# First attention of a two-block layer: key scores on 32-row strips, value matmuls 512 columns wide, one unrolled pipeline per batch

## The edit

KM, its clearing, its DMAs and their semaphores go. The score matmul of head h reads rows 32h to 32h+31 of KT and QT directly and writes bank h. The value matmuls of a step are four calls of 512 columns, placed between the scores of the next-but-one step's two units. The loops of PE and ACT, and POOL's loop, are written out: one pipeline of 64 steps per batch that empties only at the batch's end; out_T stands three steps behind the last values of its group in PE's list. Semaphore counts become constants, and the counts given in advance are dropped.

```diff
-        KM = sb("KM", [P, 2, HG, N], F16, ph0)
...
-        def stage_loads(eng, n, s, ready):
-
-            for c in range(HG):
-                r = slice(32 * c, 32 * c + 32)
-                eng.dma_start(KM[r, s, c, :], KT[r, n, :]).then_inc(ready, 16)
...
-        PAIRS = NHG // 2
-        STAGE = 16 * HG
-        UNITS = 2 * NB * CB
-        KSTEPS = NB * CB
+        GRP = NHG * CB
+        STEPS0 = GRP * NB
...
-            sp.wait_ge(S["km_zero"], 1)
-            for n in range(NBH):
-                b, s, turn = n // NHG, n % 2, n // 2
...
-                stage_loads(sp, n % NHG, s, st_dma[s])
...
-            nc.gpsimd.memset(KM[:, :, :, :], 0.0).then_inc(S["km_zero"], 1)
...
-            with pool.Fori(0, NBH // 2 - 1) as i:
-                for s in range(2):
-                    pool.wait_ge(S["av_pe"], i * (2 * KSTEPS) + (KSTEPS * (s + 1) + 4))
-                    stage_v(i * 2 + (2 + s), s)
+            for n in range(2, NBH):
+                pool.wait_ge(S["av_pe"], CB * NB * (n - 1))
+                stage_v(n, n % 2)
...
             def exponentials(b):
-                with act.Fori(PAIRS * b, PAIRS * b + PAIRS) as i:
-                    for u in range(2 * UNITS):
-                        if u % 2 == 0:
-
-                            act.wait_ge(S["av_pe"], i * (2 * KSTEPS) + (u // 2 + 1))
-                        act.wait_ge(S["qk_pe"], i * (2 * UNITS) + (u + 1))
-                        nc.scalar.activation(E[:, u % NE_SLOTS, :], PS[:, 2 * (u % 2):2 * (u % 2) + 2, :], ACT.Exp,
+                for st in range(STEPS0 * b, STEPS0 * b + STEPS0):
+                    for u in range(2):
+                        if st >= NE_SLOTS // 2:
+                            act.wait_ge(S["av_pe"], st - NE_SLOTS // 2 + 1)
+                        act.wait_ge(S["qk_pe"], 2 * st + u + 1)
+                        nc.scalar.activation(E[:, (2 * st + u) % NE_SLOTS, :], PS[:, 2 * u:2 * u + 2, :], ACT.Exp,
                                              scale=SCALE0).then_inc(S["exp_act"], 1)
...
+            def output(m):
+                dve.wait_ge(S["av_pe"], NB * (m + 1))
+                if m >= 2:
+                    dve.wait_ge(S["oT_pe"], m - 1)
+                nc.vector.tensor_copy(OS[:, m % 2, :], bank(4 + m % 2)).then_inc(S["oc_dve"], 1)
+                if m % GRP >= 1:
+                    divide(m - 1)
+                if m % GRP == GRP - 1:
+                    divide(m)
...
-            def scores(i, u):
...
-                pe.wait_ge(S["exp_act"], i * (2 * UNITS) + (u + 1))
-                if u % UNITS == 0:
-                    pe.wait_ge(st_dma[s], i * STAGE + STAGE)
-                q = QT[:, bass.ds(i % PAIRS * 2 + s, 1), CH * c:CH * c + CH].rearrange("p o n -> p (o n)")
-                for h in range(2):
-                    last = MM(PS[:, 2 * (u % 2) + h, :], KM[:, s, 2 * pair + h, P * k:P * k + P], q,
-                              start=True, stop=True)
+            def scores(st, u):
+
+                n, c, k = st // (CB * NB) % NHG, st // NB % CB, st % NB
+                if st >= 1:
+                    pe.wait_ge(S["exp_act"], 2 * st + u - 1)
+                for h in range(2 * u, 2 * u + 2):
+                    r = slice(32 * h, 32 * h + 32)
+                    last = MM(bank(h), KT[r, n, P * k:P * k + P], QT[r, n, CH * c:CH * c + CH],
                               start=True, stop=True)
                 last.then_inc(S["qk_pe"], 1)
...
+            def values(st):
+
+                m, k = st // NB, st % NB
+                s = m // CB % 2
+                pe.wait_ge(S["exp_act"], 2 * st + 2)
+                if st % (CB * NB) == 0:
+                    pe.wait_ge(S["vs_pool"], m // CB + 1)
+                if k == 0 and m >= 2:
+                    pe.wait_ge(S["oc_dve"], m - 1)
                 for c in range(HG):
-                    e = E[:, (2 * k + c // 2) % NE_SLOTS, :].rearrange("p (h q) -> p h q", h=2)
...
+                    e = E[:, (2 * st + c // 2) % NE_SLOTS, CH * (c % 2):CH * (c % 2) + CH]
+                    last = MM(PS[32 * c:32 * c + 32, 4 + m % 2, :], VS[:, s, k, c, :], e,
+                              start=(k == 0), stop=(k == NB - 1), skip_group_check=True)
+                last.then_inc(S["av_pe"], 1)
...
             def attention(b):
-                with pe.Fori(PAIRS * b, PAIRS * b + PAIRS) as i:
-                    for k in range(2 * KSTEPS + LAG):
-                        for half in range(2):
-                            if k < 2 * KSTEPS:
-                                scores(i, 2 * k + half)
-                            if k >= LAG:
-                                values(i, k - LAG, half)
-                        if k % NB == LAG + 1 and k > NB:
-                            out_T(i, k // NB - 1)
-                    out_T(i, 2 * CB - 1)
+                st0, st1 = STEPS0 * b, STEPS0 * b + STEPS0
+                for st in range(st0, st1):
+                    scores(st, 0)
+                    if st >= st0 + LAG:
+                        values(st - LAG)
+                    scores(st, 1)
+                    if st % NB == LAG + 2 and st > st0 + NB:
+                        out_T(st // NB - 1)
+                for st in range(st1 - LAG, st1):
+                    values(st)
+                out_T(st1 // NB - 1)
```

More of the change, by code:

```diff
@@ L329, in _ @@
                                     base=0, pattern=[[-1, P]], channel_multiplier=1).then_inc(S["consts"], 1)
-            nc.gpsimd.memset(shdT[:, :], 0.0)
-            nc.gpsimd.memset(KM[:, :, :, :], 0.0).then_inc(S["km_zero"], 1)
+            nc.gpsimd.memset(shdT[:, :], 0.0).then_inc(S["shd_zero"], 1)
             nc.gpsimd.memset(VS[:, :, :, :, :], 0.0)
@@ L457, in _ @@
                 head_roots(g)
-            act.sem_inc(S["exp_act"], 2)
             exponentials(0)
@@ L747, in head_T, with divide @@
                 nc.vector.tensor_copy(QT[:, :, P * k:P * k + P], src[:, 0, :, :]).then_inc(S["qkT_dve"], 1)
[L750 to L755, removed]
+            def divide(m):
+                b, n, c = m // GRP, m // CB % NHG, m % CB
+                dve.wait_ge(S["oT_pe"], m + 1)
+                src = bank(6 + m % 2).rearrange("p (t c w) -> p (t c) w", t=GT, c=HG)
+                nc.vector.reciprocal(rden[:, m % 2, :], src[:, :, HD0])
                 dve.drain()
@@ L826, in _ @@
                 output(3 + g)
-            for m in range(3 + NG, 2 * CB * PAIRS):
+            for m in range(3 + NG, GRP):
                 output(m)
@@ L842, in _ @@
                 quantise_hidden(g)
-                output(2 * CB * PAIRS + g)
+                output(GRP + g)
             residual()
-            for m in range(2 * CB * PAIRS + NG, 4 * CB * PAIRS):
+            for m in range(GRP + NG, 2 * GRP):
                 output(m)
@@ L1059, in scores @@
                               start=True, stop=True)
                 last.then_inc(S["qk_pe"], 1)
-            def values(i, k, half):
-                s, gi, kk = k // KSTEPS, k // NB, k % NB
-                if half == 0:
-                    pe.wait_ge(S["exp_act"], i * (2 * UNITS) + (2 * k + 4))
-                    if k % KSTEPS == 0:
-                        pe.wait_ge(S["vs_pool"], i * 2 + (s + 1))
-                    if kk == 0:
-                        pe.wait_ge(S["oc_dve"], i * (2 * CB) + (gi + 1))
-                cs = slice(256 * half, 256 * half + 256)
-                for c in range(HG):
-                    e = E[:, (2 * k + c // 2) % NE_SLOTS, :].rearrange("p (h q) -> p h q", h=2)
-                    last = MM(PS[32 * c:32 * c + 32, 4 + gi % 2, cs], VS[:, s, kk, c, :], e[:, c % 2, cs],
-                              start=(kk == 0 and half == 0), stop=(kk == NB - 1), skip_group_check=True)
-                if half == 1:
-                    last.then_inc(S["av_pe"], 1)
@@ L1080, in out_T @@
-            def out_T(i, gi):
-                pe.wait_ge(S["oc_dve"], i * (2 * CB) + (gi + 3))
-                pe.wait_ge(S["ao_dve"], i * (2 * CB) + (gi + 1))
+            def values(st):
[6 more added lines that the diff above has]
+                    pe.wait_ge(S["oc_dve"], m - 1)
+                for c in range(HG):
+                    e = E[:, (2 * st + c // 2) % NE_SLOTS, CH * (c % 2):CH * (c % 2) + CH]
+                    last = MM(PS[32 * c:32 * c + 32, 4 + m % 2, :], VS[:, s, k, c, :], e,
+                              start=(k == 0), stop=(k == NB - 1), skip_group_check=True)
+                last.then_inc(S["av_pe"], 1)
@@ L1083, in out_T @@
+            def out_T(m):
+                pe.wait_ge(S["oc_dve"], m + 1)
+                if m >= 2:
+                    pe.wait_ge(S["ao_dve"], m - 1)
                 for j in range(GT):
-                    last = TR(bank(6 + gi % 2)[:, P * j:P * j + P], OS[:, gi % 2, P * j:P * j + P], ident[:, :])
+                    last = TR(bank(6 + m % 2)[:, P * j:P * j + P], OS[:, m % 2, P * j:P * j + P], ident[:, :])
                 last.then_inc(S["oT_pe"], 1)
@@ L1122, in _ @@
```

(4 more changed lines are left out.)

29 lines of the change are left out of this document (4 added, 25 removed).

## What the kernel has to compute

```python
q = q / jnp.maximum(jnp.linalg.norm(q, axis=-1, keepdims=True), EPS_NORM)
k = k / jnp.maximum(jnp.linalg.norm(k, axis=-1, keepdims=True), EPS_NORM)
scale = HEAD_DIM ** 0.5
attn = jnp.einsum('bhqd,bhkd->bhqk', q, k) * scale
attn = jax.nn.softmax(attn, axis=-1)
out = jnp.einsum('bhqk,bhkd->bhqd', attn, v)
```

## The kernel as it stood

| | us |
|---|---|
| median of 3 runs | 961.28 |
| span of the profiled execution | 961.3 |
| busy in it: PE | 898.8 |
| busy in it: ACT | 739.6 |
| busy in it: DVE | 673.8 |
| exps of the first attention (L441), 256 | 260.6 |
| score matmuls (L1058), 512 | 156.1 |
| value instructions (L1075), 2048 | 160.4 |

### One profiled run, no edit

One profiled execution on the slowest core, in us unless ns is written; L12 is line 12 of the kernel. 1 busy time (PEld: TensorE's weight loads), 2 busy tenths in 40 slices (PEclk: granted clock), 3 DMA queues, 4 the chain that ended last, 5 costly groups with the idle time before them and its releaser, 6 DMA issues.

```text
span 961.3 us, 18422 instructions
## 1 busy us (share of the span) xinstructions
PE 898.8 (93%) x5540; PEld 553.0 (58%) x5540; DVE 673.8 (70%) x1358; ACT 739.6 (77%) x1265; POOL 41.6 (4%) x42
## 2 busy tenths in 40 slices
PE   3779999999999999998799999999999999999997
PEld 2522222245222222877477777777777777777775
DVE  8743642225576200598399999999999999999997
ACT  2769989965988889555488888787888877788886
POOL 4700000000000000040000000000000000000000
PEclk9969999999999999999899999999999999999999
DMA  4000000000000000000677778777778877777873
GB/s 112 1 23 7 7 12 0 0 1 23 2 12 10 3 0 0 2 12 28 168 183 197 201 201 198 196 197 194 196 199 198 196 194 190 203 188 197 197 197 100
DMA packets 68310, 101.94 MB, mean 106 GB/s; under 512 B 29783, under 2 KB 46455, under 8 KB 68279
## 3 DMA queue, kind: packets, MB, share of 16 engines
q1 hardware_dynamic: 68278, 101.54, 42.0%
HBM read 97.04 MB, written 2.36 MB: 103 GB/s over the span
## 4 chain that ended last, share of the span: by engine, by line
PE 71%; DMA 9%; DVE 8%; SPq 3%; ACT 3%; issue 3%; DVEq 1%; POOL 0%; POOLq 0%; ACTq 0%
PE PS L1075 15%; PE PS L1058 14%; DMA wg_raw<-in_L_ffn_w_gate_dram 9%; PE PS L1366 6%; PE PS L1368 6%; PE PS L1367 6%; PE PS L1373 5%; PE PS L1375 5%; PE PS L1374 5%; SPq L231 3%; PE PS L1153 2%; DVE HM L963 2%; PE PS L1345 1%; ACT SI L586 1%; PE PS L1084 1%
## 5 line engine op out<-in xcount | busy, mean ns | idle before, releaser
L441 ACT ACTIVATE E<-PS 128x1024 f32<-128x1024 f32 x256 | 260.6, 1025 | 32.4 <-PE PS L1058 14.3
L586 ACT ACTIVATE SI<-PS 128x512 f32<-128x512 f32 x320 | 191.9, 600 | 85.4 <-PE PS L1368 84.3
L963 DVE TENSOR_TENSOR HM<-SI,CWB 128x512 f32<-128x512 f32 x320 | 221.5, 692 | 37.4 <-ACT SI L586 14.7
L968 DVE TENSOR_TENSOR HLo<-HM,HH 128x512 fp32r<-128x512 f32 x320 | 218.9, 684 | 0.1
L380 ACT ACTIVATE HH<-HM 128x512 fp32r<-128x512 f32 x320 | 199.2, 623 | 4.1 <-DVE HM L963 4.0
L1058 PE MATMUL PS<-QT,KM 128*128 x512 | 156.1, 388 | 11.2 <-DMA KM<-KT 4.9
L1075 PE MATMUL PS<-E,VS 128*32 128x256 f32 x2048 | 160.4, 390 | 0.0
L768 DVE COPY OS<-PS 128x512 f32<-128x512 f32 x16 | 11.1, 692 | 179.8 <-PE PS L1075 179.8
L1366 PE MATMUL PS<-XH,wgH 128*128 128x512 f32 x320 | 134.2, 419 | 0.0
L1373 PE MATMUL PS<-HH,wdH 128*128 128x512 f32 x320 | 128.1, 400 | 0.9 <-DVE HLo L968 0.9
L1375 PE MATMUL PS<-HH,wdL 128*128 128x512 f32 x320 | 126.8, 396 | 0.0
(11 more groups left out here) (215 smaller groups left out, 860.6 us busy)
## 6 DMA issues: line engine op xcount, KB each, us to landing
CWB<-combine_weights SPq DMA_DIRECT2D x320, 256.0 KB, 3.9
wg_raw<-in_L_ffn_w_gate_dram SPq DMA_DIRECT2D x80, 64.0 KB, 3.4
wd_raw<-in_L_ffn_w_down_dram SPq DMA_DIRECT2D x80, 64.0 KB, 3.8
KM<-KT SPq DMA_DIRECT2D x32, 64.0 KB, 2.0
X<-in_L_attn_x_dram SPq DMA_DIRECT2D x4, 256.0 KB, 3.9
combine_weights<-CWT SPq DMA_DIRECT2D x2, 512.0 KB, 2.9
out_dram<-X SPq DMA_DIRECT2D x4, 256.0 KB, 2.9
combine_weights<-CWT SPq DMA_DIRECT2D x2, 128.0 KB, 3.0
```

The source lines that it names most:

```text
L441: nc.scalar.activation(E[:, u % NE_SLOTS, :], PS[:, 2 * (u % 2):2 * (u % 2) + 2, :], ACT.Exp, scale=SCALE0).then_inc(S["exp_act"], 1)
L586: nc.scalar.activation(SI[:, slot % 2, :], bank(4 + slot % 2), ACT.Silu).then_inc(S["s_act"], 1)
L963: TT(HM[:, slot % 4, :], SI[:, slot % 2, :], CWB[:, q, half, CH * c:CH * c + CH], ALU.mult)\
L968: TT(HLo[:, slot % 4, :], HM[:, slot % 4, :], HH[:, slot % 4, :].bitcast(F32), ALU.subtract)\
```

## Forecast, written ahead of the run

TensorE's instruction order was taken to set the attention stage, with 17% slack on ScalarE. Gains of 24.2 us in the first batch, 23.4 in the second and 0.3 at the ends, 47.9 of 961.3, gave 913 us; range 898 to 943.

## Timing with the edit

Run time went down by 4.5%.

The changed kernel takes **918.38 us** (median of 4 runs, 916.73 to 920.5) against 960.89 (960.23 to 965.87) for the kernel before beside it: the ratio is 0.9553 with a 95% interval of 0.9522 to 0.9583, 4.5% faster. Forecast were 913 us and a range of 898 to 943.

The account below looks back on a forecast made before the run.

Parts of the forecast that it names:

- Strips side by side: In PE's score matmuls: a pair on two 32-row strips overlaps and takes 0.33 us with its gap, instead of 0.54.
- Values 512 wide: In PE's value matmuls: half the instructions for the same columns, 1.0 us per step where two halves cost 1.14.
- deeper drain: Rival at PE's switches between scores and values: 0.2 us each for 0.09, pair 0.43, values 1.1; 929 us, chance 0.10.
- Scores to exp: From the start of a pair of scores to its exp on ScalarE: 0.43 us, against 0.64 in the old loop.
- Output transposes: Between PE's steps: each of seven per batch makes the next scores 0.4 us late, 2.8 us per batch.
- Staging copies gone: Before the first batch: scores start at about 53.7 us, the table load ends last, first exp at 56.7 instead of 58.80.
- The memset "at nothing": KM's clearing on POOL in the first microseconds: nobody waited for it, so removing it gains nothing.
- First exp of the second batch: At the second batch's start: the exp comes 0.43 us after its scores, at 238.9 for 239.10.
- The cold clock: First batch's start: PE at 1.2 GHz until 64 us costs 2 us; no charge in the second batch.
- if the clock falls within the stage: Sign of being wrong: PE's clock dropping during the attention stage of a batch.
- The clock is no rival of weight: PE's clock within the stage stays up, since PE would work 1.74 of each 1.93 us.
- Ends: From a batch's last exp to the output copy: 1.15 us instead of 1.30, a gain of 0.15 per batch.

Follow-up runs that it names:

- Number 3: The changed kernel with score matmuls over all 128 rows instead of the head's 32; 946.4 us, one run.
- number 1: The changed kernel with ScalarE's wait for the scores put ahead of its wait for a free slot of E; 913.06 us, ratio 0.9495.
- number 2: The changed kernel with the old clearing of KM on GpSimd put back, the buffer otherwise unused; 919.88 us, one run.
- 4: The changed kernel with score matmuls over all 128 rows and value matmuls in halves of 256 columns; 957.64 us, one run.
- 8: number 1 with the four transposes of an output spread over four steps, one in each; 911.17 us, ratio 0.9473.
- number 7: number 1 with six and one extra unread matmuls behind the first two steps' scores of each batch; 911.77 us, ratio 0.9466.
- number 5: The changed kernel with value matmuls in halves of 256 columns, strips kept; 935.01 and 938.07 us in two runs, 979.64 and 1013.01 in two others.
- number 9: Two kernels: number 1 with extra matmuls in the second batch, and values wide for 16 steps then halves (907.46 us), or halves in every step (935.5 us).
- number 6: number 1 with values wide in the first 16 steps of each batch and in halves of 256 columns after; 909.69 us, ratio 0.9451.

## Afterwards

### Why the prediction was right, and where it missed

By medians the change brought 42.5 us, the sum said 47.9. The direction, the mechanism and the range held; that the total came so near is in part luck, since errors of either sign offset each other. Step by step:

- **Strips side by side: right.** 0.33 was taken for a pair, 0.32 measured, the second matmul 0.003 us behind the first. Number 3 shows the other end of the bound, 0.54. By the Trainium skill (TensorE: Matmul & The Clock Gate, Part 3) four 32-row tiles run 3.07 times as fast as one after another. No run here has four; for two tiles it is 0.54 / 0.32 = 1.7 times.
- **Values 512 wide: right.** 1.0 taken, 0.995 to 1.00 measured; no deeper drain at the switch from row strips to column strips (that rival wanted 1.1, and 0.43 for the pair).
- **Scores to exp: mis-sized.** 0.43 taken, 0.49 measured, so a step of 1.90 for 1.875: 64 x 0.025 = 1.6 us per batch. I read 0.41 in the old loop, where the wait for the scores rides on the exp, and did not look at which of ScalarE's two waits does so in the new one. With the order turned round (number 1) the distance is 0.44 and the step 1.87, the forecast's.
- **Output transposes: mis-sized, the other way.** 0.4 each taken; a group of 16 exps takes 15.46 us, 0.26 over 8 x 1.90. Seven of them: 1.0 us less. The two errors nearly cancel: a group was forecast at 15.4.
- **Staging copies gone: right.** The table load ends last and the first exp comes 3.09 us after the last QT copy's end (54.43 - 51.34; forecast 56.7 - 53.58 = 3.1).
- **The memset "at nothing": wrong.** "Nobody waited" for it by a semaphore, but VectorE's casts stood 6.9 us longer beside it. This is the -2.3 of the table's first row; number 2 gives it back with 2.0.
- **First exp of the second batch: wrong.** Forecast 0.43 after its scores, measured 1.76: the table load moved behind a wait. I took the table load's place from the old kernel, where it was ahead. That it costs 1.26 us is shown by number 1 (seam 31.3 us for 32.6). The seam is shorter than forecast all the same, because the scores came 30.8 us after the last exp where before they came 32.75. Most of that is the clock and not the change: it fell in the seam of before and not in that of after. In number 2, with the same work there as after, it fell too, and the scores came 32.27 us after the last exp. So it goes in all the edits: 30.8 without a fall in the seam, 32.3 with one (numbers 2, 3, 4 and 8). What let it fall in some executions and not in others is open. The rows stand below this list.
- **The cold clock: right in the first batch, missed in the second.** 2 us were charged to the first (gaps of 2.33 and 1.20, together 1.7 over 0.92 each), none to the second. There one gap is 2.39, 1.4 over the 1.03 of number 7, because ScalarE has four exps to do before the first values can start and TensorE waits. That is the prediction's own sign of being wrong, "if the clock falls within the stage"; it came, at the stage's start, and cost 1.4 us. "The clock is no rival of weight" held for this kernel and not for its neighbour: number 5 has the same work in another order and loses about 14 us per batch to it (133.5 cold and 119.1 warm in number 9).
- **Ends, VectorE's fit, loop turn: nothing seen against them.** The quantiser was never late at a transpose. Two gaps of 1.58 in the first batch, for 1.31 (0.5 us in all), are ScalarE's own: at the first of them its wait for the scores is done at 112.63 and the exp starts at 112.97, 0.34 later instead of 0.06. Why is open; with the waits exchanged (number 1) neither shows.
- **Span and time.** The time is 2.1 to 2.25 us above the span in the executions of after and of its variants (917.9 and 915.7), 1.9 to 2.0 in those of before. I set the span of before, 961.3, equal to the median because the numbers agreed; it belongs to an execution of about 963.3. Of the 5.4 us between 913 and 918.4, 2.2 come from this and 2.3 from the pieces of the table; the rest is 913.4 rounded down and a profiled run 0.5 below the median. Of the pieces the last stretch is the largest, 2.4: it is untouched by the change and lasts 574.8 to 580.6 us over the kernels here, so it can't be told from scatter.

The clock in the seam, from the tables of stretches of before, after and number 2, in this order:

```profile
210.00:213.40 3.40, 3.40 (x18) 3.38 (x17) 1.53 (x3) 2.58 (x4) 0.00 (x0) 0.51 0.02 5
```

```profile
180.00:210.00 30.00, 27.81 (x168) 18.63 (x168) 14.73 (x33) 14.26 (x28) 0.40 (x1) 1.00 0.00 1
```

```profile
186.00:188.00 2.00, 2.00 (x12) 1.95 (x11) 0.21 (x1) 1.86 (x4) 0.00 (x0) 0.50 0.00 0
```

Whole times can't divide the 42.5 us, since that last stretch alone differs by 5.6 us between numbers 3 and 4. The stages can: of the 42.7 us by which the two became shorter, strips bring 25.4, width 16.6 and the unrolled pipeline 0.7 (numbers 3 and 4, one execution each, the parts undone in this order). The start is 4.4 us shorter: 2.1 of it lie behind the last QT copy and are the staging's, the rest goes with the memset (2.0 in number 2). The seam is 0.8 shorter, less than the 1.5 that the clock makes there, and the last stretch 2.3 longer; together that is 45.6 us between the two profiled spans.

### What to carry to other kernels

When a change makes the second engine the bound, its waits become the path: put the wait that ends last nearest the instruction that needs it, and look which work, a table load above all, has slipped behind a wait. An instruction that nobody waits for can still hold another engine that shares a port with it, so price it by its neighbours' durations with and without it. And before you fill a slack, ask at which clock the new loop starts: keep TensorE busy over the seam, or enter the loop by a form that has been seen to bring the clock up. And when the parts of a change are weighed by undoing them one at a time, compare the stages that the edit touches, not whole times with a stretch in them that scatters.

### What was not expected of the hardware

- TensorE at 1.2 GHz while its records show it busy 10.00 of 10 us, for some 30 us on end, in the loop of strips and halves (number 5), and at 2.4 GHz in the very same loop when it was entered at that level (number 9, in the one execution with a trace; number 6 after wide steps). What ends the cold stretch is not settled; in number 5 the clock rose about 1 us after the start of each batch's first output transposes (91.28 and 258.28 us).
- A cast of 128 columns on VectorE took 8.80 us beside GpSimd's memsets and 1.93 beside a short one.
- Two 32-row matmuls on neighbouring strips start 0.003 us apart; with the switch to column strips, a pair and its gap take 0.32 us, no more than one 128-row matmul of 512 columns with its gap (0.54 - 0.23 = 0.31).
